# Joining the v and state products of a chunked linear attention, with a score buffer per chunk

## The edit

- **Stationary operand.** `v_state` holds, for each head, the first 64 rows of v of the chunk on partitions 0 to 63 and the state on partitions 64 to 127. A DMA issued by ScalarE copies the v rows there (`copy_v`); VectorE adds to the state there.
- **Moving operand.** `stacks[c]` has three slots of 64 tokens per head: slot 0 holds the masked scores of tokens 0 to 63 over decayed q of the same tokens, slot 1 the masked scores of tokens 64 to 127, slot 2 zeros over the decayed q of tokens 64 to 127. There is one stack per chunk of a block.
- **Products of the outputs.** Per head, one product of 128 columns (slots 0 and 2 against `v_state`) and one of 64 columns (slot 1 against v) replace two products of 128 columns. The first chunk of a sequence keeps one product of 128 columns.
- **ScalarE.** It weights while squaring, with one instruction per pair r and a scale per partition (8 per chunk instead of 2), and decays the state with 16 instructions on 64x64.
- **GpSimd.** It decays q with two 64x1024 instructions per chunk, both chunks ahead of the block's attention, and no longer decays the state, weights squares or adds the bias.
- **ffn.** p6 continues the sum of p1: ScalarE copies p1's bank into p6's before p6 starts (`begin_z_bank`), and VectorE adds one part fewer per block.
- **k.** The transposes are written as matmuls with a start flag on the first only, and VectorE decays the k of both chunks after the masking of the first.

```diff
-        QL_OFF = V_OFF + CHUNKS * C
-        ST_OFF = QL_OFF + 2 * C
+        KD_OFF = V_OFF + CHUNKS * C
+        ST_OFF = KD_OFF + C
         SM_OFF = ST_OFF + 2 * PR * P
-        ARENA = SM_OFF + H * T
+        ARENA = SM_OFF + H * 3 * D
...
-        state = arena[:, ST_OFF:SM_OFF].rearrange("p (k r e) -> p k r e", k=2, r=PR)
-        scores_m = arena[:, SM_OFF:ARENA].rearrange("p (h e r t) -> p h e r t", h=HALF, e=2, r=CPH)
-
-        b_turned = arena[:, SM_OFF:ARENA].rearrange("p (c j t) -> p c j t", c=CHUNKS, j=NCB)
+        v_state = arena[:, ST_OFF:SM_OFF].rearrange("p (k r e d) -> p k r e d", k=2, r=PR, e=2)
+
+        stack_even = arena[:, SM_OFF:ARENA].rearrange("p (s e r t) -> p s e r t", s=3, e=2, r=PR)
...
+        with nc.sbuf_tensor("stack_odd", [P, 3, 2, PR, D], F32) as stack_odd:
+            pass
+        o_row = sb("o_row", [P, CPH, T])
+        o_split = sb("o_parts", [P, 3, 2, CPH, T], F16)
+        sb("stack_odd_last", [P, 2, PR, D])
+        stacks = stack_even, stack_odd
...
+        def copied(i, c):
+
+            return DMA * sum(not is_first(chunk(k, c)) for k in range(i + 1))
+
+        def joined(g):
+
+            return v_state[:, passes_on(g) % 2, :, :, :]
...
-                begins = SHARED[name] == name
+                begins = name in ("p1", "p5")
                 if begins:
                     b = free_bank("product", i, name)
                 else:
                     b = bank_of("product", i, SHARED[name])
-                    if name == "p2":
-                        pe.wait_ge(s_zbase, i - 1)
-
-                    taken = {"p2": (s_zpart, of_zpart(i, 0)), "p7": (s_zpart, of_zpart(i, 1)),
-                             "p4": (s_zpart, of_zpart(i, 2)), "p3": (s_z, of_z(i, 1, 1))}
+                    taken = {"p2": (s_zseed, i - 1), "p6": (s_zseed, i - 1), "p7": (s_zpart, of_zpart(i, 0)),
+                             "p4": (s_zpart, of_zpart(i, 1)), "p3": (s_z, of_z(i, 1, 1))}
...
-                        ins = pe.transpose(ring[:, b, j * P:(j + 1) * P], of, ident[:, :])
+                        ins = pe.matmul(ring[:, b, j * P:(j + 1) * P], of, ident[:, :], start=j == 0, stop=j == CPH - 1,
+                                        is_transpose=True, skip_group_check=True)
...
-                if not is_first(g):
-                    pe.wait_ge(s_ql, HALF * takes_over(g) + half + 1)
-                    if half == 0:
-                        pe.wait_ge(s_st, 2 * passes_on(g))
+                if not is_first(g) and half == 0:
+                    pe.wait_ge(s_ql, 2 * takes_over(g) + 2)
+                    pe.wait_ge(s_st, 2 * passes_on(g))
+                    pe.wait_ge(s_vcopy[c], copied(i, c))
+                    if takes_over(g) == 0:
+                        pe.wait_ge(s_zeros, CHUNKS)
                 if half == 0:
                     for by in v_at(i, c):
                         pe.wait_ge(*by)
                 pe.wait_ge(s_scm, 2 * (n + 1))
                 for j in range(CPH):
                     r = half * CPH + j
-                    if not is_first(g):
+                    to = [att_ps[e * D:(e + 1) * D, half, j, :].rearrange("p (s t) -> p s t", s=2) for e in range(2)]
+                    v = [v_tok[:, c, r * P + e * D:r * P + (e + 1) * D] for e in range(2)]
+                    if is_first(g):
                         for e in range(2):
-                            pe.matmul(att_ps[e * D:(e + 1) * D, half, j, :],
-                                      state[:, passes_on(g) % 2, r, e * D:(e + 1) * D], q_decay[:, r, :],
-                                      start=True, stop=False, skip_group_check=True)
+                            ins = pe.matmul(to[e], v[e], stacks[c][:, 0:2, e, r, :], start=True, stop=True)
+                        continue
+
                     for e in range(2):
-                        ins = pe.matmul(att_ps[e * D:(e + 1) * D, half, j, :],
-                                        v_tok[:, c, r * P + e * D:r * P + (e + 1) * D],
-                                        scores_m[:, half, e, j, :], start=is_first(g), stop=True,
-                                        skip_group_check=True)
+                        pe.matmul(to[e], joined(g)[:, r, e, :], stacks[c][:, 0:3:2, e, r, :],
+                                  start=True, stop=False, skip_group_check=True)
+                    for e in range(2):
+                        ins = pe.matmul(to[e][:, 1, :], v[e], stacks[c][:, 1, e, r, :],
+                                        start=False, stop=True, skip_group_check=True)
...
                 if summed_at_once(chunk(i, c)):
                     pe.wait_ge(s_sq, HALF * (chunk(i, c) + 1))
-                    pe.wait_ge(s_sum_cols, 1)
+                    pe.wait_ge(s_ones, 6)
                     for r in range(PR):
-                        ins = pe.matmul(to[:, 0:1], sq[:, 0, r, :], sum_cols[:, r, :],
+                        ins = pe.matmul(to[:, 0:1], sq[:, 0, r, :], mean_w[:, :],
                                         start=r == 0, stop=r == PR - 1)
...
             def begin_z12(i):
-                dve.wait_ge(s_ffn, of_product(i, "p1"))
+                dve.wait_ge(s_ffn, of_product(i, "p6"))
                 dve.wait_ge(s_beta, chunk(i, 0) + 1)
                 dve.wait_ge(s_add, of_out(gate_left(i), 0, 1))
-                add_product(i, 0, 1, "p1", 0)
-
-            def go_on_z12(i):
-                dve.wait_ge(s_ffn, of_product(i, "p6"))
-                dve.wait_ge(s_zpart, of_zpart(i, 0))
-                add_product(i, 0, 1, "p6", 1)
+                add_product(i, 0, 1, "p6", 0)
 
             def take_z11(i):
                 dve.wait_ge(s_ffn, of_product(i, "p2"))
                 add_product(i, 0, 0, "p1")
 
-            def go_on_z22(i):
-                dve.wait_ge(s_ffn, of_product(i, "p7"))
+            def begin_z22(i, name):
+
+                dve.wait_ge(s_ffn, of_product(i, name))
                 dve.wait_ge(s_beta, chunk(i, 1) + 1)
-                dve.wait_ge(s_zbias, HALF * (i - 2) + 1)
-                add_product(i, 1, 1, "p6", 2)
+                dve.wait_ge(s_add, CHUNKS * HALF * (gate_left(i) + 1))
+                add_product(i, 1, 1, SHARED[name], 1)
+
+            def end_z22(i, name):
+                dve.wait_ge(s_ffn, of_product(i, name))
+                dve.wait_ge(s_zpart, of_zpart(i, 1))
+                add_product(i, 1, 1, SHARED[name])
...
             def mask_scores(i, c):
                 g = chunk(i, c)
...
                     dve.wait_ge(s_cut, 1)
 
                     dve.wait_ge(s_wout, w_n["qkv", QKV_TILES - 1])
-                if c == 0 and i > 0 and by_products(i - 1):
+                if c == 1 and i > 0 and by_products(i - 1):
 
                     dve.wait_ge(s_ops, of_o_product(i - 1, "p3"))
+                early = slice(0, P if is_first(g) else D)
                 for half in range(HALF):
+                    hs = slice(half * CPH, (half + 1) * CPH)
                     dve.wait_ge(s_sc, HALF * g + half + 1)
-                    if g > 0:
-                        dve.wait_ge(s_o, HALF * (g - 1) + half + 1)
-                    for e in range(2):
-                        dve.tensor_tensor(scores_m[:, half, e, :, :], att_ps[:, 2 * half + e, :, :],
-                                          mask[:, e, half * CPH:(half + 1) * CPH, :], ALU.mult).then_inc(s_scm, 1)
+                    if i > 0:
+                        dve.wait_ge(s_o, of_half(i - 1, c, half))
+                    for s, rows in enumerate((early, slice(0, P))):
+                        ts = slice(s * D, (s + 1) * D)
+                        dve.tensor_tensor(stacks[c][rows, s, :, hs, :], att_ps[rows, 2 * half:2 * half + 2, :, ts],
+                                          mask[rows, :, hs, ts], ALU.mult).then_inc(s_scm, 1)
...
                 for e in range(2):
-                    rows, cs = slice(e * D, (e + 1) * D), slice(e * D, (e + 1) * D)
-                    to = state[rows, (n + 1) % 2, :, cs]
+                    rows = slice(e * D, (e + 1) * D)
+                    to = v_state[D:P, (n + 1) % 2, :, e, :]
                     if is_first(g):
...
-                    begin_z12(i)
-                    if not is_last(chunk(i, 1)):
-                        decay_k_tokens(i, 1)
+                    for k in range(CHUNKS):
+                        if not is_last(chunk(i, k)):
+                            decay_k_tokens(i, k)
                     weight_o(i, 0, 0)
                     weight_o(i, 0, 1)
                     add_state(i, 0)
-                    go_on_z12(i)
+                    begin_z12(i)
...
+            def copy_v(i, c):
+
+                g = chunk(i, c)
+                if is_first(g):
+                    return
+                for by in v_at(i, c):
+                    act.wait_ge(*by)
+                if g > 1:
+                    act.wait_ge(s_o, HALF * (g - 1))
+                else:
+                    act.wait_ge(s_wout, w_n["qkv", QKV_TILES - 1])
```

(164 more changed lines are left out.)

36 lines of the change are left out of this document (9 added, 27 removed).

## The computation

```python
# x: (4, 1024, 1024) float32; H, D, T = 16, 64, 128
xn = _layernorm(x, axis=-1)
s = _L0_attn_ref(xn, qkv_w, qkv_norm_w, proj_w, proj_norm_w, norm_w, s)
g = _silu(_L0_ffn_ref(xn, weight, bias))
x = x + s * g
...
# in _L0_attn_ref; weights are rounded to -1, 0, 1 times a scale
h = _rmsnorm(x, qkv_norm_w, eps)
qkv = h @ _weight_quant(qkv_w).T
...
def step(S, qkv_c):
    qi, ki, vi = qkv_c
    scores = jnp.einsum('bhtd,bhsd,hts->bhts', qi, ki, mask)
    intra = jnp.einsum('bhts,bhsd->bhtd', scores, vi)
    cross = jnp.einsum('bhtd,ht,bhde->bhte', qi, lam_t, S)
    o = scale * (intra + cross)
    kv = jnp.einsum('bhtd,ht,bhte->bhde', ki, lam_rev, vi)
    return (lam_T * S + kv, o)
...
out = _rmsnorm(out, norm_w, 1e-06)
out = _rmsnorm(out, proj_norm_w, eps) @ _weight_quant(proj_w).T
...
# in _L0_ffn_ref
return jnp.einsum('bsi,oi->bso', x, w_ste) + bias
```

## Where the time went without the edit

| | before |
|---|---|
| time, median of 3 runs | 1314.64 us (1313.74 to 1314.86) |
| span of the profiled execution | 1314.2 us |
| TensorE (PE) busy | 1289.1 us, 98% |
| weight loads (PEld) | 824.8 us, 63% |
| VectorE (DVE) | 1008.4 us, 77% |
| ScalarE (ACT) | 617.4 us, 47% |
| GpSimd (POOL) | 600.4 us, 46% |
| chain that ended last | PE 94%, DVE 2%, ACT 2%, DMA 1%, issue 1% |
| granted TensorE clock | 9 tenths or more in every slice |

### One profiled run, no edit

How to read it: one execution, slowest core, us unless ns; L and a number is a source line. 1 busy time by engine, 2 the same in 40 slices (tenths; PEclk the granted TensorE clock), 3 DMA queues, 4 the chain that set the end, 5 groups by cost and what they waited for, 6 DMA issues and landing times.

```text
span 1314.2 us, 25908 instructions
## 1 busy us (share of the span) xinstructions
PE 1289.1 (98%) x10263; PEld 824.8 (63%) x10263; DVE 1008.4 (77%) x1567; ACT 617.4 (47%) x1216; POOL 600.4 (46%) x537
## 2 busy tenths in 40 slices
PE   4999999999999999999999999999999999999998
PEld 2577767675665757566574656657566575756655
DVE  7888367687676887878788787877878788787755
ACT  5884144344434635446354544644436363544621
POOL 1442785955354435354432535435333443535352
PEclk9999999999999999999999999999999999999999
DMA  9631101203012030210303011030300304021020
GB/s 361 248 97 66 57 34 37 101 33 106 1 38 100 17 121 18 76 46 18 121 17 120 18 57 65 17 121 18 94 28 19 119 17 121 17 58 49 1 65 32
DMA packets 33433, 90.32 MB, mean 69 GB/s; under 512 B 10529, under 2 KB 10785, under 8 KB 33314
## 3 DMA queue, kind: packets, MB, share of 16 engines
q1 hardware_dynamic: 33024, 88.65, 20.0%
q10 hardware_dynamic: 290, 0.02, 0.0%
HBM read 71.85 MB, written 16.81 MB: 67 GB/s over the span
## 4 chain that ended last, share of the span: by engine, by line
PE 94%; DVE 2%; ACT 2%; DMA 1%; issue 1%; SPq 0%; POOL 0%; DVEq 0%; ACTq 0%; POOLq 0%
PE ring L854 20%; PE ring L787 13%; PE ring L813 13%; PE ring L839 12%; PE ring L1012 10%; PE ring L988 5%; PE att_ps L892 4%; PE att_ps L942 4%; PE att_ps L938 4%; PE ring L904 2%; PE att_ps L919 2%; PE ring L867 1%; PE ring L754 1%; DMA raw<-in_ffn_w 1%; ACT junk L1951 1%
## 5 line engine op out<-in xcount | busy, mean ns | idle before, releaser
L854 PE MATMUL ring<-b_lo,qkv_q 128*128 128x256 f16 x1216 | 268.2, 272 | 0.0
L854 PE MATMUL ring<-b_hi,qkv_q 128*128 128x256 f16 x1216 | 268.2, 273 | 0.0
L2532 POOL TENSOR_TENSOR xt<-xt,gate_even 128x512 f32<-128x512 f32 x58 | 90.6, 1564 | 172.5 <-DVE gate_even L1626 131.8
L854 PEld LDWEIGHTS ring<-b_hi,qkv_q 128*128 128x128 fp8e4 x1216 | 120.2, 99 | 15.8 <-issue 0.4
L854 PEld LDWEIGHTS ring<-b_lo,qkv_q 128*128 128x128 fp8e4 x1216 | 118.9, 98 | 15.6
L2506 POOL TENSOR_TENSOR sq<-sq,cols 128x1024 f32<-128x1024 f32 x29 | 55.0, 1896 | 126.8 <-DVE b_lo L1423 118.6
L2094 ACT ACTIVATE gate_even<-gate_even 128x512 f32<-128x512 f32 x60 | 37.3, 625 | 136.2 <-DVE gate_even L1454 136.1
L942 PE MATMUL att_ps<-arena 128*64 128x128 f32 x1024 | 95.0, 273 | 0.0
L938 PE MATMUL att_ps<-arena 128*64 128x128 f32 x896 | 88.5, 276 | 0.0
L1523 DVE TENSOR_TENSOR arena<-att_ps,mask 128x512 f32<-128x512 f32 x128 | 79.3, 680 | 11.0 <-PE att_ps L892 11.0
L2385 POOL TENSOR_TENSOR ln<-ln,small 128x3 f32<-128x3 f32 x32 | 37.4, 1168 | 100.2 <-DVE ln L1311 99.3
(11 more groups left out here) (298 smaller groups left out, 3523.1 us busy)
## 6 DMA issues: line engine op xcount, KB each, us to landing
xt<-in_x SPq DMA_DIRECT2D x60, 512.0 KB, 3.7
out<-xt SPq DMA_DIRECT2D x31, 512.0 KB, 2.7
raw<-in_qkv_w SPq DMA_DIRECT2D x24, 512.0 KB, 15.8
y<-in_x_turned SPq DMA_DIRECT2D x14, 512.0 KB, 5.9
y_odd<-in_x_turned SPq DMA_DIRECT2D x14, 512.0 KB, 6.7
raw<-in_ffn_w SPq DMA_DIRECT2D x8, 512.0 KB, 9.8
norm_rows<-norm_out SPq DMA_DIRECT2D x14, 256.0 KB, 6.0
raw<-in_proj_w SPq DMA_DIRECT2D x6, 512.0 KB, 4.7
```

The costliest lines, as they stand in the source:

```text
L854: ins = pe.matmul(ring[:, b, e * BT:(e + 1) * BT], qkv_q[:, cb, o:o + P], part[:, cb, :], start=(cb == 0 and part is b_hi and (e == 0 or i ...
L2532: pool.tensor_tensor(o, o, gate_of(i)[:, c, cs], ALU.add).then_inc(s_add, 1)
```

## Expected

The prediction took TensorE to bound the kernel: 1314.6 us, less 21 for the narrower output products, plus 2 given back, makes about 1295.5 us, between 1291 and 1304. Chances: faster 0.93, same 0.03, slower 0.04.

## On the chip

The edit hardly moved the run time (-0.49%).

| | before | after |
|---|---|---|
| time, median | 1314.66 us (1313.74 to 1314.86) | 1308.33 us (1304.94 to 1309.47), 4 runs |
| ratio, after to before | | 0.9951, 95% interval 0.994 to 0.9963 |
| span of the traced execution | 1314.2 us | 1303.7 us |

The account below looks back on a forecast made before the run.

Parts of the forecast that it names:

- TensorE sets the time, and only its work and new waits count: Whole kernel: TensorE, busy 98% of the span with 94% of the chain, sets the time; its longest wait is 12.5 us.
- The outputs of a chunk that reads the state shrink from 3.65 to 2.83 us: Output products, state-reading chunks: 16 of 128 columns (1.80 us) and 16 of 64 (1.03 us) replace 32 of 128.
- That is worth 20 to 23 us, 21 in the sum: Output products on TensorE: 0.7 to 0.8 us less in 28 of 32 chunks; 21 us entered the forecast.
- The decay of q on GpSimd, about 10 us for both chunks, still fits: GpSimd ahead of the masking: four instructions of twice the length replace four of 1.25 us; about 10 us fits.
- ScalarE: squares of 2.4 us, 2 us of slack, no harm in the steady state: ScalarE, each chunk: 8 squares take 2.4 us instead of 2 in 1.07 us; about 2 us of slack before next scores.
- The strongest rival of the forecast: ScalarE behind in every block: scores wait 0.9 us in 32 chunks, 29 us in all, about 1322 us; slower 0.04.
- 2 us given back in all: Costs of the copied v, q's decay on GpSimd and the squares, including 0.6 us in the last chunk: 2 us together.

Follow-up runs that it names:

- The second trace: The changed kernel as it is, run again to be traced: 1306.00 us, median of two (1304.91 and 1307.09), the slower one traced.

## Afterwards

### Why the prediction was wrong

The prediction said 1295.5 us, a gain of 21 us on TensorE less 2 us given back; the kernel took 1308.3 us.

The main cause of the outcome, in runs: the kernel before with only the 64-column product took 1297.3 us, 16.9 us less than before. The changed kernel with GpSimd's decay of q cut to half its length took 1298.0 us. The changed kernel itself took 1308.3 us. So the narrower product gained 16.9 us, everything else in the change cost 0.7 us net, and the decay of q, on 64 instead of 128 partitions and so 1024 elements long instead of 512, took back 10.3 us: 1314.2 - 16.9 + 0.7 + 10.3 = 1308.3. The parts depend on the order in which they are taken: in the changed kernel the narrower product is worth 12.6 us, as with the 128-column product put back it took 1320.9 us.

- **TensorE sets the time, and only its work and new waits count.** Right. Its share of the chain was 94%, and putting the 128-column product back into the changed kernel cost 12.6 us.
- **The outputs of a chunk that reads the state shrink from 3.65 to 2.83 us.** Right to the hundredth: 740.55 to 743.38 us in the trace, and the same 0.82 us less in 23 of 28 such chunks, the other five having a wait among the products or right behind them.
- **That is worth 20 to 23 us, 21 in the sum.** Oversized by 4 us. With that change alone the time fell by 16.9 us. In its trace TensorE was busy 20.9 us less but idle 2.8 us longer, as the output norm and the split outputs of VectorE and GpSimd no longer came in time. At 98% busy such waits are just not there yet; making TensorE's work 1.6% shorter uncovered them. The rest of the 4 us is not placed.
- **The decay of q on GpSimd, about 10 us for both chunks, still fits.** This step failed. The duration was right (4.8 us per chunk in block 1, 5.3 in block 0), but it did not fit everywhere. What was not looked at is what runs beside it and behind it. In block 0 it lay beside VectorE's weight rounding, whose instructions of 0.78 us took up to 2.82 us (1.76 beside the short decay of the kernel before), so the masked scores came late, TensorE stood idle 1.9 us and chunk 0 lost 3.2 us in all. In block 1 GpSimd makes its weight sums in one row, 3.6 us later than before because block 0 had ended later; then 9.6 us of decays stand ahead of the last sum instead of 7.2, and the scale of the output norm was ready at 196.0 us instead of 189.4. TensorE waited 3.6 us for it, and chunk 3 lost 4.4 us. In block 3 the decay and the weight sum behind it lay beside four VectorE products with two inputs in SBUF (1.2 us each alone, up to 4.7 us here), and one of two traces shows TensorE waiting 3.0 us for VectorE's sum of v. The prediction read one steady block, block 8, where GpSimd had been free from 717 to 727 us; the loss is in the first four: set start against start with the trace of the half decay, a trace of the changed kernel loses 2.2 us at chunk 0, 3.6 us at chunk 3 and 3.8 us in block 3, and nothing from 344 us on.
- **ScalarE: squares of 2.4 us, 2 us of slack, no harm in the steady state.** The duration held (eight squares in 2.2 us in block 8) and so did the slack: they ended at 730.6 us and the next scores started at 732.9. The strongest rival of the forecast, ScalarE late in every block, falls: with all of ScalarE's new work kept and only the decay of q cut, the kernel took 1298.0 us. Two squares instead of eight in the changed kernel did bring 5.1 us in the timed runs (1303.2 us), but only 1.6 us between the traces. The likely reason is that both changes remove the same wait in block 3; this is not shown.
- **2 us given back in all.** It was 10.3 + 0.7 us, and another 4 us were missing from the product's own term. That is why the time fell by 6.3 us and not by 19.

The order on GpSimd shows that the loss is a matter of place as well as of length. With the decay of block 0 held back until the scores of chunk 0 are masked, and the norm's scale made ahead of the last weight sum, the kernel took 1303.6 us: 4.7 us came back with no work taken away. The 1.9 us and 3.6 us waits were gone, but waits of 2.8 us in chunk 3 and 3.0 us in block 3 stood in their place.

VectorE was slowed in later blocks too, where TensorE did not wait for it: with the half decay VectorE's busy time fell from 998.4 to 967.2 us, its instructions being the same, and most of the instructions that became shorter lie behind block 3.

The Trainium skill, "SBUF — State Buffer", section "Who interferes with whom", says that GpSimd's only SBUF port pair is VectorE's second pair. It says that a VectorE instruction with two SBUF inputs contends with a GpSimd instruction that reads SBUF. It says too that a VectorE instruction in a mode that uses both ports contends with GpSimd, and that the one that issues second is blocked for the whole of the other. The traces agree: a VectorE product that began beside GpSimd's weight sum of 4.7 us in block 3 took 4.7 us and ended 1.1 us after that sum. By the same section the masking, which reads one input from PSUM, should not suffer, and the trace agrees: four took 2.48 us in block 3, beside a weight sum on GpSimd, and 2.48 us in block 0 with GpSimd quiet.

For the length, the Trainium skill, "GPSIMD Engine Reference", section "3.1 Elementwise — side-by-side cycle accounting", gives about 2.6 cycles per element for a product of two inputs; the estimate at its 1.2 GHz is 2.2 us for 1024 elements per partition and 1.1 for 512, and the traces agree nearly, with 2.4 and 1.25 us.

### What to carry to other kernels

Stacking two operands on the halves of the partitions took 0.82 us off the products of a chunk, but what writes one half works on 64 partitions and took about twice as long on GpSimd (2.4 us instead of 1.25 us for an instruction); put that on an engine that has the time in every block, not only in the steady one. When work moves on GpSimd, list the VectorE instructions that will run beside it, above all those with two SBUF inputs, and read the first blocks, where one-off work (weight rounding, weight sums) fills both engines, apart from the others. A saving on an engine that is busy 98% is an upper bound: take off the waits that it uncovers (here 2.8 us of idle time from the product alone).

### What the runs showed of the hardware

- TensorE's granted clock fell to half in the first trace of the changed kernel around the new waits: the mean is 0.94 over 95 to 125 us and 0.93 over 180 to 205 us, and 1.00 everywhere else from 32 us on. The engine had just been idle 1.9 us and 3.6 us. With the clock at the lower of its two levels (1.2 GHz) for nearly all of them, the outputs of chunk 0 took 3.45 us (103.37 to 106.82) instead of 2.0:

```profile
95.00:125.00 30.00, 27.11 (x316) 0.94 0.26 80
180.00:205.00 25.00, 21.23 (x264) 0.93 0.08 22
```

  (columns: window, its length, TensorE busy and its instructions, granted clock, DMA share, GB/s). The second trace has the wait of 1.9 us, and one of 3.0 us in block 3, with the full clock behind them, so not every such wait is followed by a fall. At chunk 0 the fall did not decide the time: the second trace, at the full clock there, lost the same 3.2 us, as TensorE then waited 1.4 us for ScalarE's squares instead of 0.3. The Trainium skill, "TensorE: Matmul & The Clock Gate", section "What's actually happening", puts this down to the activity of the engine; the trace agrees as far as both falls follow idle time.
- The copy of v for the joined operand, 256 KB by a DMA that ScalarE issues, landed in 2.9 us (median of 28) and cost no visible wait:

```profile
arena<-arena ACTq DMA_DIRECT2D x28, 256.0 KB, 2.9
```
